# Delta rule: the two upper levels of a triangular inverse in 32x32 and 64x64 array tiles, with announced loop returns

## The edit

At level 5 each unit's products run on 32x32 tiles of the array (tile_position names row and column of the tile), and at level 6 on one 64x64 tile. Only the blocks that the level needs are computed, so the masks fall away there: W5 and W6 hold plain copies. Level 4 is as before, with one Lv in place of three. TensorE gets a semaphore increment (settled) after waits of the upper levels. The loops of the five engines in the delta rule are made by rounds, with hint_back_edge=True. In matmuls of a slot, level 5 had 4 in multiply_at and 8 in multiply_tx and gets 8 and 12; level 6 had 4 and 4 and keeps them. On ScalarE, a group of level 5 had two copies and gets three smaller ones.

```diff
@@ -268,7 +268,9 @@
-        Lv = sb("Lv", [P, SOLVED, U, P])
+        Lv = sb("Lv", [P, U, P])
+        W5 = sb("W5", [P, U, 32])
...
@@ -574,12 +576,14 @@
+        def rounds(engine, n):
+            return nc.Fori(0, n, engines=bass.OrderedEngineSet([engine.engine]), hint_back_edge=True)
...
@@ -1242,7 +1285,7 @@
-                with pe.Fori(0, HP) as q:
+                with rounds(pe, HP) as q:
...
@@ -888,16 +892,24 @@
                                          scale=onorm[:, 0:1]).then_inc(zt_copied.sem, 1)
                 def copy_level(s, c, l):
-                    n = 1 << l
+                    T, X = Tm[:, (c - 1) % 2], Xm[:, ring(c, -1)]
                     for gi in range(2):
                         act.wait_ge(tx_ready.sem, tx_ready.step(s, 2 * (l - FIRST) + gi + 1))
                         b = bank[2 + gi]
-                        t1, _ = halves(grp(Tm[:, (c - 1) % 2], gi), n)
-                        _, x2 = halves(grp(Xm[:, ring(c, -1)], gi), n)
-                        if l < LEVELS - 1:
-                            nc.scalar.activation(t1, b[:, 128:256].rearrange("p (u m n) -> p u m n", u=2, n=n), ACT.Copy)
-                        nc.scalar.activation(x2, b[:, 256:384].rearrange("p (u m n) -> p u m n", u=2, n=n), ACT.Copy
-                                             ).then_inc(tx_copied.sem, 1)
+                        us = slice(2 * gi, 2 * gi + 2)
+                        if l == 4:
+                            t1, _ = halves(T[:, us], 16)
+                            _, x2 = halves(X[:, us], 16)
+                            nc.scalar.activation(t1, b[:, 128:256].rearrange("p (u m n) -> p u m n", u=2, n=16), ACT.Copy)
+                            last = nc.scalar.activation(x2, b[:, 256:384].rearrange("p (u m n) -> p u m n", u=2, n=16), ACT.Copy)
+                        elif l == 5:
+                            nc.scalar.activation(T[32:64, us, 0:32], b[32:64, 128:192].rearrange("p (u n) -> p u n", u=2), ACT.Copy)
+                            for r in (0, 64):
+                                last = nc.scalar.activation(X[r:r + 32, us, r + 32:r + 64],
+                                                            b[r:r + 32, 256:320].rearrange("p (u n) -> p u n", u=2), ACT.Copy)
+                        else:
+                            last = nc.scalar.activation(X[0:64, us, 64:P], b[0:64, 256:384].rearrange("p (u n) -> p u n", u=2), ACT.Copy)
+                        last.then_inc(tx_copied.sem, 1)
                 for i in range(5):
                     first_tap(-2, i)
@@ -1030,14 +1042,19 @@
                             ALU.mult, ALU.mult).then_inc(am_ready.sem, 1)
                 def mask_level(s, l):
-                    n = 1 << l
                     for gi in range(2):
                         dve.wait_ge(at_ready.sem, at_ready.step(s, 2 * (l - FIRST) + gi + 1))
                         b = bank[2 + gi]
-                        for u in range(2):
-                            l1, _ = halves(Lv[:, l - FIRST, 2 * gi + u:2 * gi + u + 1, :], n)
-                            last = nc.vector.tensor_tensor(l1[:, 0], b[:, u * 64:(u + 1) * 64].rearrange("p (m n) -> p m n", n=n),
-                                                           level_masks[:, l - 1, :].rearrange("p (m n) -> p m n", n=n), ALU.mult)
+                        us = slice(2 * gi, 2 * gi + 2)
+                        if l == 4:
+                            for u in range(2):
+                                l1, _ = halves(Lv[:, 2 * gi + u:2 * gi + u + 1, :], 16)
+                                last = nc.vector.tensor_tensor(l1[:, 0], b[:, u * 64:(u + 1) * 64].rearrange("p (m n) -> p m n", n=16),
+                                                               level_masks[:, l - 1, :].rearrange("p (m n) -> p m n", n=16), ALU.mult)
+                        elif l == 5:
+                            last = nc.vector.tensor_copy(W5[:, us, :], b[:, 0:64].rearrange("p (u n) -> p u n", u=2))
+                        else:
+                            last = nc.vector.tensor_copy(W6[64:P, us, :], b[64:P, 0:128].rearrange("p (u n) -> p u n", u=2))
                         last.then_inc(masked.sem, 1)
                 for i in range(6):
@@ -1198,37 +1215,63 @@
                     last.then_inc(out_ready.sem, 1)
+                def settled():
+                    pe.sem_inc(pe_settles, 1)
+
                 def multiply_at(s, c, l):
-                    n = 1 << l
+                    A, T = AM[:, ring(c, -1), :, 0, :], Tm[:, (c - 1) % 2]
                     if l == FIRST:
                         pe.wait_ge(x_in.sem, x_in.before(s))
                         pe.wait_ge(diag_filled.sem, diag_filled.before(s))
                         pe.wait_ge(tx_copied.sem, tx_copied.before(s))
                     for gi in range(2):
+                        b = bank[2 + gi]
                         if l == FIRST and gi == 1:
                             pe.wait_ge(ss_copied.sem, ss_copied.after(min(s, SLOTS - 1) if isinstance(s, int) else s))
                         if l > FIRST:
                             pe.wait_ge(tx_copied.sem, tx_copied.step(s, 2 * (l - FIRST - 1) + gi + 1))
-                        t1, _ = halves(grp(Tm[:, (c - 1) % 2], gi), n)
+                            settled()
                         for u in range(2):
-                            last = nc.tensor.matmul(bank[2 + gi][:, u * 64:(u + 1) * 64].rearrange("p (m n) -> p m n", n=n),
-                                                    AM[:, ring(c, -1), 2 * gi + u, 0, :], t1[:, u], start=True, stop=True)
+                            v = 2 * gi + u
+                            if l == 4:
+                                t1, _ = halves(T[:, v:v + 1], 16)
+                                last = nc.tensor.matmul(b[:, u * 64:(u + 1) * 64].rearrange("p (m n) -> p m n", n=16),
+                                                        A[:, v, :], t1[:, 0], start=True, stop=True)
+                            elif l == 5:
+                                for r in (0, 64):
+                                    last = nc.tensor.matmul(b[r + 32:r + 64, u * 32:(u + 1) * 32], A[r:r + 32, v, r + 32:r + 64],
+                                                            T[r:r + 32, v, r:r + 32], start=True, stop=True, tile_position=(r, r + 32))
+                            else:
+                                last = nc.tensor.matmul(b[64:P, u * 64:(u + 1) * 64], A[0:64, v, 64:P], T[0:64, v, 0:64],
+                                                        start=True, stop=True, tile_position=(0, 64))
                         last.then_inc(at_ready.sem, 1)
                 def multiply_tx(s, c, l):
-                    n = 1 << l
                     x = Xm[:, ring(c, -1)]
                     for gi in range(2):
                         b = bank[2 + gi]
                         pe.wait_ge(masked.sem, masked.step(s, 2 * (l - FIRST) + gi + 1))
-                        _, x2 = halves(grp(x, gi), n)
-                        l1, _ = halves(grp(Lv[:, l - FIRST], gi), n)
+                        if l > FIRST:
+                            settled()
                         for u in range(2):
-                            if l < LEVELS - 1:
-                                nc.tensor.matmul(b[:, 128 + u * 64:128 + (u + 1) * 64].rearrange("p (m n) -> p m n", n=n),
-                                                 x[:, 2 * gi + u, :], l1[:, u], start=True, stop=True)
-                            last = nc.tensor.matmul(b[:, 256 + u * 64:256 + (u + 1) * 64].rearrange("p (m n) -> p m n", n=n),
-                                                    Lv[:, l - FIRST, 2 * gi + u, :], x2[:, u], start=True, stop=True)
+                            v = 2 * gi + u
+                            if l == 4:
+                                _, x2 = halves(x[:, v:v + 1], 16)
+                                l1, _ = halves(Lv[:, v:v + 1], 16)
+                                nc.tensor.matmul(b[:, 128 + u * 64:128 + (u + 1) * 64].rearrange("p (m n) -> p m n", n=16),
+                                                 x[:, v, :], l1[:, 0], start=True, stop=True)
+                                last = nc.tensor.matmul(b[:, 256 + u * 64:256 + (u + 1) * 64].rearrange("p (m n) -> p m n", n=16),
+                                                        Lv[:, v, :], x2[:, 0], start=True, stop=True)
+                            elif l == 5:
+                                nc.tensor.matmul(b[32:64, 128 + u * 32:128 + (u + 1) * 32], x[32:64, v, 32:64], W5[32:64, v, :],
+                                                 start=True, stop=True, tile_position=(32, 32))
+                                for r in (0, 64):
+                                    last = nc.tensor.matmul(b[r:r + 32, 256 + u * 32:256 + (u + 1) * 32], W5[r + 32:r + 64, v, :],
+                                                            x[r + 32:r + 64, v, r + 32:r + 64], start=True, stop=True,
```

(21 more changed lines are left out.)

## The computation

```python
def step(S, inp):                        # one token of one head
    qt, kt, vt, gt, bt = inp
    S = S * jnp.exp(gt)[..., None, None]
    v_old = jnp.einsum('bhk,bhkv->bhv', kt, S)
    delta = (vt - v_old) * bt[..., None]
    S = S + jnp.einsum('bhk,bhv->bhkv', kt, delta)
    ot = jnp.einsum('bhk,bhkv->bhv', qt, S)
    return (S, ot)
...
x = x + _layernorm(_L0_attn_ref(...))    # the delta rule
x = x + _layernorm(_L0_ffn_ref(...))
x = x + _layernorm(_L1_attn_ref(...))
x = x + _layernorm(_L1_ffn_ref(...))
```

## Baseline

| | |
|---|---|
| time, median of 3 runs (lowest, highest) | 3132.57 us (3130.69, 3134.57) |
| the profiled execution's own time, its span | 3131.31 us, 3129.1 us |
| TensorE (PE) busy | 2743.3 us, 88% |
| PE weight loads (PEld) busy | 2121.3 us, 68% |
| VectorE (DVE), ScalarE (ACT), GpSimd (POOL) busy | 58%, 47%, 33% |
| PE, DVE, ACT, POOL busy in 900 to 1100 us, of 200 us | 194.94, 133.39, 135.58, 112.49 us |
| granted TensorE clock in 900 to 1100 us | 0.99 of full speed |

### One profiled run, no edit

How to read it: one execution, slowest core, us unless ns; L and a number is a source line. 1 busy time by engine, 2 the same in 40 slices (tenths; PEclk the granted TensorE clock), 3 DMA queues, 4 the chain that set the end, 5 groups by cost and what they waited for, 6 DMA issues and landing times. The chain is left out here.

```text
span 3129.1 us, 56290 instructions
## 1 busy us (share of the span) xinstructions
PE 2743.3 (88%) x16071; PEld 2121.3 (68%) x16071; DVE 1800.6 (58%) x4601; ACT 1457.5 (47%) x4052; POOL 1021.4 (33%) x3016
## 2 busy tenths in 40 slices
PE   3999999999999999999999759683999963799995
PEld 3798998998989989989899635441333322455553
DVE  3666666666667666667676341354665656434335
ACT  1676666666666667666666411032545531011110
POOL 2455554555555555555555220100000002000001
PEclk7999999999999999999999879895999986899998
DMA  1111111111111111111111010102222303000000
GB/s 47 39 43 47 42 43 39 42 46 43 35 47 42 46 37 42 46 43 36 47 43 39 16 42 0 37 0 31 38 42 47 51 12 103 1 0 0 0 0 27
DMA packets 253715, 108.20 MB, mean 35 GB/s; under 512 B 119392, under 2 KB 245728, under 8 KB 253376
## 3 DMA queue, kind: packets, MB, share of 16 engines
q1 hardware_dynamic: 253376, 104.30, 14.3%
HBM read 63.68 MB, written 23.59 MB: 28 GB/s over the span
## 5 line engine op out<-in xcount | busy, mean ns | idle before, releaser
L964 DVE SCALAR_TENSOR_TENSOR dr_conv<-PS,dr_cw,dr_conv 128x256 f32<-128x256 f32 x1185 | 571.8, 483 | 316.7 <-ACT dr_conv L818 288.5
L1097 PE MATMUL PS<-Xc,dr_Wp 128*128 128x262 f32 x1584 | 441.4, 401 | 24.3 <-DMA dr_cw<-in_conv_w 19.7
L818 ACT ACTIVATE dr_conv<-PS,dr_cw 128x256 f32<-128x256 f32 x395 | 191.5, 485 | 289.6 <-PE PS L1097 265.5
L1980 PE MATMUL PS<-XT,ex_W 128*128 x640 | 289.9, 597 | 30.7 <-PEq L1967 30.7
L1097 PEld LDWEIGHTS PS<-Xc,dr_Wp 128*128 128x128 f32 x1584 | 275.3, 194 | 54.9 <-DMA dr_cw<-in_conv_w 21.3
L1230 PE MATMUL PS<-dr_Xm,dr_Lv 128*128 128x64 f32 x1560 | 268.0, 274 | 0.0
L196 POOL TENSOR_TENSOR n_rstd<-n_rstd,half 128x16 f32<-128x16 f32 x4 | 11.6, 2896 | 779.5 <-DVE n_rstd L165 779.5
L1774 DVE TENSOR_REDUCE at_mx<-PS 128x1 f32<-128x128 f32 (+7 forms) x256 | 180.7, 751 | 123.9 <-PE PS L1649 123.9
L726 POOL TENSOR_TENSOR dr_Db<-dr_Db,dr_Dm 32x14 f32<-32x14 f32 (+6 forms) x896 | 228.4, 255 | 70.6
L1755 ACT ACTIVATE at_PT<-PS 128x512 f32<-128x512 f32 (+3 forms) x384 | 169.9, 488 | 170.9 <-PE PS L1676 133.0
L722 POOL TENSOR_TENSOR dr_Dm<-dr_Db 32x14 f32<-32x14 f32 (+6 forms) x896 | 224.6, 251 | 60.1
(11 more groups left out here) (233 smaller groups left out, 5773.4 us busy)
## 6 DMA issues: line engine op xcount, KB each, us to landing
dr_am<-dr_AM SPq DMA_DIRECT2D x64, 256.0 KB, 2.3
dr_Tm<-dr_t SPq DMA_DIRECT2D x64, 256.0 KB, 2.9
dr_Xm<-dr_x SPq DMA_DIRECT2D x64, 256.0 KB, 3.5
dr_Wp<-in_L_W_qkv SPq DMA_DIRECT2D x96, 64.0 KB, 1.9
at_qs<-at_QP SPq DMA_DIRECT2D x96, 64.0 KB
at_ks<-at_QP SPq DMA_DIRECT2D x96, 64.0 KB
ex_W<-in_w SPq DMA_DIRECT2D x1, 2560.0 KB, 15.6
dr_Wg<-in_L_W_ab SPq DMA_DIRECT2D x18, 128.0 KB, 3.4
```

The source lines that it names most:

```text
L818: nc.scalar.activation(conv[:, kind, hh::2, :], bank[i % 2][:, 0:B * CW].rearrange("p (b n) -> p b n", b=B)[:, :, 0:P], ACT.Copy, scale=cw ...
L964: ins = nc.vector.scalar_tensor_tensor(out, src[:, :, j:j + P], cw[:, hh, kind, j:j + 1], out, ALU.mult, ALU.add)
L1097: last = nc.tensor.matmul(bank[i % 2][:, 0:B * CW].rearrange("p (b n) -> p b n", b=B), Wp[:, k, kind, hh, :], Xc[:, (c + 2) % NC, k, :, :] ...
L1980: last = nc.tensor.matmul(bk[:], w[:, k, e, :], XT[:, k, ds(n * 4 * P, 4 * P)], start=(k == 0), stop=(k == KD - 1))
```

## Measured

New time over old: 0.9727, so faster.

The changed kernel takes 3048.36 us (median of 4 runs, 3041.54 to 3051.80) against 3133.57 for the kernel before, measured beside it: ratio 0.9727, 95% interval 0.9708 to 0.9745, 85 us less. The profiled execution took 3051.8 us, with a span of 3050.0.

What follows compares the result with a forecast made beforehand. TensorE was taken to bound the loop; 3132.6 - 35 (shorter slots) + 8 (wait on ScalarE) - 27 (announced return) = 3079 us, put at 3077 for a possible small gain at level 6. Range 3030 to 3125 us.

Steps and rivals of the forecast that it cites:

- The bound: Loop that the change touches: TensorE bounds it, idle only at the loop's return, 30.2 us in 7 returns.
- The price of a small product: Levels 5 and 6: loads shrink with columns, floor near 45 ns; 4.2 us a slot becomes 2.65, 1.55 less.
- The change of tiling: Going in and out of tiled groups: 0.25 us each, four groups a slot, 1.0 us a slot lost.
- The wait on ScalarE: First group of level 6 may wait for ScalarE's three copies, a tenth or two of a microsecond; some 8 us back.
- The return: Loop's return: announcing it saves most of TensorE's wait for issue, 27 of 30 us.
- The other side: Levels 5 and 6: products not below 75 ns, changes 0.5 us or more; about 3234 us, chance of slower 0.09.

## Afterwards

### Why the prediction was right, and which of its terms were not

The change gave 85 us (3133.57 to 3048.36); 3077 was forecast, 56 us less, with 3030 to 3125 as the range. The direction and the two causes were right; nearly every size was off, and it was partly luck that the total came out as close. The small products and the changes of tiling turned out cheaper than forecast, by some 1.3 us a slot together, while the stop before level 6, forecast at 0.13 us, took about 1 us. The tiles were forecast at 27 us and gave 39 alone; the returns were forecast at 27 and gave 41.

**The bound.** Forecast: TensorE has no idle time in the loop of the delta rule but at its return, so whatever shortens its stream shortens the slot. That held in the main. One reading was incomplete: TensorE already waited 7.4 us in the loop for weights that come by DMA, and this wait grew. With the tiles alone, the loops as before, the kernel took 3093.87 us, 39 us less than before; with the announced returns alone it took 3091.33 us, 41 us less. These two are the causes of the measured outcome, in about equal halves.

**The price of a small product.** Forecast: weight loads bound the products, they shrink with the columns, and a floor of 45 ns for issue leaves level 5 at 1.8 us and level 6 at 0.85. No row showed those 45 ns, and the step was wrong at both levels. The 40 instructions of level 5 took 0.37 + 0.37 = 0.74 us, where its 24 full-array ones had taken 2.57: 24 in 0.37 us is 15 ns each, far less than the 106 ns that one of their weight loads lasts, so loads overlap, and there is no floor of 45 ns for the stream. The step with 24 instructions names three positions of the array and the one with 16 names two; both took 0.37 us, so each position took about 46 ns for one of its eight instructions, however many positions ran beside it. That speaks for tiles working side by side; no run put all products of level 5 into one position, so the share of the smaller size by itself stays open. The Trainium skill, "TensorE: Matmul & The Clock Gate", section "Part 3: Packing small matmuls — row/col tiling", states that a weight load for another row group is pulled ahead of running products; the 15 ns between instructions whose loads last 106 agree. At level 6 all products of a step name one and the same tile. Eight instructions took 0.60 us where they had taken 0.84, 75 ns each where 53 were forecast. With level 6 back on the full array and level 5 in tiles the kernel took 3058.18 us, so the 64x64 tiles are worth some 10 us; the 32x32 tiles of level 5 are worth 33 beside the announced returns (3091.33 us without them).

**The change of tiling.** Forecast: 0.25 us for each of four tiled groups, 1.0 us a slot, taken from the column-tiled groups of the attention stage. Measured on the full-array neighbours: 0.49 us a slot, about 0.10 on the group ahead of a tiled one and 0.05 on the group behind it. The mechanism was right and its forecast about twice the measured size. The Trainium skill, "TensorEngine Tiling (Array Packing)", section "Key Properties", says that changing the mode drains the engine; the 0.10 and 0.05 us by which the neighbours grew agree.

**The wait on ScalarE.** Forecast: a tenth or two of a microsecond a slot, about 8 us in all, before level 6. The rows show 0.38 + 0.28 us idle a slot, 41.9 us in the loop. Read from start to start the stop is about 1 us a slot, some 60 us (estimate), because the idle time in the rows begins after a modelled drain. This is the term that the prediction had most wrong. ScalarE's copies fell to an eighth of their elements but not of their price: they start 0.23 us apart, and there are three in a group where there were two, while the products of level 5 ahead of them shrank from 1.73 to 0.37 us and no longer cover them. With the copies in another order, two of three before the release, the idle time fell to 8.9 us and the kernel's time to 3026.80; about 0.5 us of stop a slot is left even there.

**What was not forecast at all.** Shorter slots leave less time for the weights of the next pair of heads. TensorE waited 7.4 us for them before, 20.9 in the changed kernel and 19.0 with the tiles alone, but only 8.8 with the returns alone. Of the 54 us that the 64 shorter slots (0.84 us each) could give, the tiles alone therefore gave 39. Of the missing 15, longer waits are 12 (19.0 less 7.4), and two of these waits were followed by a low granted clock (0.62 and 0.54 over 3 us).

**The return.** Forecast: 27 of the 30 us that TensorE waits for issue. Measured: 41. The step that failed is that a return costs its idle time. After a pause of 4.3 us the granted clock lay at 0.50 of full speed, the lower level of 1.2 GHz in place of 2.4, while the first 16 instructions ran, and these took 3.55 us in place of 1.78, so a return cost about 6.4 us. With the returns announced there is neither pause nor low clock. How the announcement does it inside the chip isn't shown by these runs.

**The other side.** Forecast: slower if the small products don't go below 75 ns each and a change of tiling costs 0.5 us or more. Level 6 stopped at 75 ns, so the first half held for 64x64 tiles; level 5's 15 to 23 ns and the 0.15 us of a change settled it.

### What to carry to other kernels

Tiles paid most where a step named several of them: 32x32 products in two and three positions went from 105 to 23 and 15 ns an instruction. The 64x64 products, all on one tile, saved 0.24 us in a group of eight instructions, and the change of tiling took 0.15 of it. When a step on the bounding engine gets four times shorter, count what it used to cover: here the copies behind it became the next wait, and releasing the next product by the copies that it needs brought 21.6 us. Read such a stop from start to start, as idle time in the rows leaves out what lies under a modelled drain. Look at the granted clock behind a pause of TensorE before pricing it by its idle time alone.

### What had not been expected of the hardware

- Instructions of 32x32 tiles in three positions issue every 15 ns (24 in 0.37 us), those in two positions every 23 ns (16 in 0.37 us), though each weight load lasts 106 ns.
- The pause at a loop's return, 4.3 us of TensorE, was followed each of seven times by a granted clock of 0.50: 3.55 us for what takes 1.78. In the changed kernel a wait of 2.58 us for weights was followed by the same; the window behind it had a granted clock of 0.68, timeline and windows of TensorE:

```profile
1234.64 1.26 PE L1114 MATMUL PS<-Xc,dr_Wp 128*128 128x262 f32 x4 [2.58 <-DMA dr_cw<-in_conv_w]
1237.41 2.67 PE L1124 MATMUL PS<-dr_Wg,Xc 128*128 128x256 f32 x8
```

```profile
1234.64:1240.00 5.36, 5.36 (x21) 0.68 0.30 79
```

  Not every pause does this. Of the seven waits for these weights in the changed kernel, 2.1 to 2.6 us long, three had a low clock behind them and four full speed. In the kernel with the copies in another order a wait of 3.05 us had full speed behind it (1.00) and one of 2.04 us a clock of 0.59 over 3 us, so the length of the pause alone doesn't decide it.
- A ScalarE copy of 32x64 elements starts 0.23 us after the one before it, one of 128x128 elements 0.16 us after: four of those in 0.63 us at level 4 of the same kernel. An eighth of the elements cost more, not less. The kernel with the copies in another order points at the partitions: its last two copies of level 5, which use partitions 0 to 31 one after the other, take 0.22 us together (1009.26 to 1009.48), 0.11 each, while those that change partitions from one to the next still take 0.23. ScalarE there, timeline:

```profile
1009.26 0.32 ACT L915 ACTIVATE dr_Xm<-PS 32x64 f32<-32x64 f32 x2
1009.48 0.66 ACT L892 ACTIVATE dr_ZT<-PS,dr_onorm 128x512 f32<-128x512 f32 x1
```

  No run was made to test this by itself.
